# Expert output product of two steps at once with key_out stationary, and the inputs' product moved to the even steps

## The chip, the cores and the metric

The kernel runs on one core of one Trainium2 chip. The metric is the device time of one execution in microseconds, lower is better. The kernel before was timed in three runs: 504.47, 506.57 and 508.84 us, median 506.57 us. The profiled execution took 506.19 us, of which 504.4 us lie between its first and its last instruction (the span).

Five engines work side by side, each in the order of its own program: PE (matmuls; its loads of the stationary operand are listed apart, as PEld), DVE (vector work), ACT (activation functions and copies), POOL (GpSimd) and SP (which starts the transfers). They wait for each other by semaphores. A wait holds everything that stands behind it on its engine.

## The reference, cut to what matters

Two layers over 4 x 1024 tokens of 128 features. The first is a gated recurrence with a layer norm; it is done before the part that the change touches. The second is a feed-forward layer that picks its experts by product keys:

```python
xn = (x - mu) * rsqrt(var + BN_EPS) * gamma + beta          # over all tokens
q = (xn @ w_q.T).reshape(b, n, 2, h, kd).transpose(2, 0, 1, 3, 4)
sim = einsum('pbnhd,hkpd->pbnhk', q, keys)                  # 2 halves x 8 heads x 32 keys
s, i = top_k(sim, 8)                                        # in each half
scores, pk = top_k(s[0][..., :, None] + s[1][..., None, :], 8)
idx = take_along_axis(all_idx, pk, axis=-1)                 # 8 heads x 8 of 1024 experts
o = einsum('bnd,bnhkd->bnhk', inputs, key_in[idx])
o = gelu(o) * softmax(scores)
return einsum('bnhk,bnhkd->bnd', o, key_out[idx])
```

The result is added to the layer's input and normed (layer norm) once more. There are 1024 experts, and `key_in` and `key_out` are 1024 x 128.

## The kernel before, in words

No row of `key_in` or `key_out` is gathered. For each token the kernel builds a dense row of 1024 weights (zero where an expert is not picked), computes the products of the token with all 1024 rows of `key_in`, applies GELU, multiplies by the weights, and multiplies the 1024 numbers by `key_out`. The 4096 tokens go in 16 steps of 256 (`NS`, m = 0 to 15), or 8 pairs of steps, here called quads, of 512 (`NCH`, q = 0 to 7). The experts are laid out as 64 x 16: 64 on partitions, j = 0 to 15 along the free dimension. The two 64-partition halves of the array (e = 0, 1) hold different tokens of a step.

The parts, by the names of the functions:

- `scores(m)` (PE, L943): the similarities of a step; `sims_out`, `normed` (ACT, L416, L408) serve it. DVE finds the greatest eight and their indices (`greatest` L662, `indices` L671), then of the sums (`top_sums` L678), and packs and picks codes (`pack` L685, `pick` L711). `pick(m-1)` stands in DVE's step m, and its second half waits for `high_copied(m-1)` (ACT, L437).
- `lists_turned(m)` (PE, L951) turns the picked codes and weights; `lists_out` (ACT, L452) copies them back to SBUF.
- `hots_of(m, hf)` (DVE, L739, L742, L746) makes one-hot vectors of half a step.
- `scatter(m, hf)` (PE, L966): 256 tiny matmuls of 16 columns which make the dense weights; `p_out(m, hf)` (ACT, L461) copies these out of PSUM.
- `experts_in(q)` (PE, L976): the product of 512 tokens with `key_in`, in 8 groups of 4 matmuls of 256 columns; `gelus(q)` (ACT, L469) applies GELU to each group. There are two PSUM banks for the groups, so the third group waits for the first GELU.
- `weigh(m, hf)` (POOL, L307; for the last step DVE, L848): GELU times weight, into `gl`.
- `experts_out(m)` (PE, L992): 32 matmuls of f32. Stationary is `gl` (64 experts x 128 tokens), moving is `key_out` (`ko`, 64 x 128). The sums come out with tokens on partitions, as the residual needs them.
- `residual(q)` (DVE, L756 to L766) adds and takes the statistics of a quad, `spread2` (ACT, L477), `scales` (DVE, L771, L773) and `norm_out` (ACT, L483) finish it, and SP stores it. For the last quad this is done by halves: `last_residual` (L821 to L829), `last_scales`, `spread2_half`, `norm_out_half` (L497).

The order is written out by hand, one loop over m for each engine. On PE step m is: `lists_turned(m-2)`, `scores(m+1)`, `scatter(m-3, 1)`, `experts_out(m-4)`, in odd steps `experts_in`, then `scatter(m-2, 0)`. On ACT step m is: `p_out(m-3, 0)`, `lists_out(m-2)`, `exps`, `high_copied(m-1)`, `p_out(m-3, 1)`, `gathered` (L432), `low_halves` (L427), `sims_out(m+1)`, `normed(m+2)`, `convert(m-1)` (L447), and then either `gelus` (with `signs`, L442, in between) or `signs` alone. `GELU_STEP` says in which steps the inputs' product and its GELUs stand: 0, 1, 3, 5, ..., 13. After step 15 each engine has its own list of what is left. A matmul of f32 is two records in the trace (16 steps of 32 matmuls make the 1024 records of L992).

## Time and profile before

| | us |
|---|---|
| median of 3 runs (lowest to highest) | 506.57 (504.47 to 508.84) |
| profiled execution | 506.19 |
| its span | 504.4 |
| PE busy in the span | 368.0 (73%) |
| DVE busy | 423.2 (84%) |
| ACT busy | 244.6 (48%) |
| POOL busy | 188.2 (37%) |
| mean granted clock of PE | 0.773 of full |

A busy share is an average over stages. What an engine waited for, and which chain of work ended last, say more of what bounds a stage. "issue" in place of a releaser means that the engine stood still though nothing that the profile shows held it. The granted clock of PE has two levels in the rows, 0.50 (1.2 GHz) and 1.00 (2.4 GHz).

### The profile page before, as it was taken

How to read it: one execution, taken by the hardware profiler on the slowest of the kernel's cores; microseconds unless marked ns; L12 is line 12 of the kernel's file. 1: busy time of each engine (PE TensorE's matmuls, PEld its weight loads, DVE VectorE, ACT ScalarE, POOL GpSimd, SP SyncE). 2: the span in 40 equal slices, each digit the busy share in tenths (PEclk: the TensorE clock that was granted, in tenths of full speed). 3: DMA queues.
4: the chain of work that ended last, by engine and by line, in shares of the span. 5: the costliest groups of instructions: out<-in, count | busy, mean ns of one | idle time of the engine just before them, and what ended most of it. 6: DMA issues, size and time to landing. Idle time of an engine off the chain costs nothing.

```text
span 504.4 us, 24264 instructions
## 1 busy us (share of the span) xinstructions
PE 368.0 (73%) x10097; PEld 276.4 (55%) x10097; DVE 423.2 (84%) x2699; ACT 244.6 (48%) x413; POOL 188.2 (37%) x335
## 2 busy tenths in 40 slices
PE   5999856656657868876978886888788785946565
PEld 3466543322444647474648654765667465845564
DVE  1458986997999899999999989988998999699405
ACT  2898564676253526642644563536443661233004
POOL 1014250442335370727173535433452446414210
PEclk9979967889577698786976696669677967675659
DMA  8800000000000000000000000000000000000001
GB/s 240 182 1 1 2 0 1 1 3 0 4 3 3 4 5 3 4 27 5 2 5 25 4 2 5 26 4 3 4 25 5 3 3 27 3 5 5 25 4 43
DMA packets 7662, 8.96 MB, mean 18 GB/s; under 512 B 896, under 2 KB 6912, under 8 KB 7424
## 3 DMA queue, kind: packets, MB, share of 16 engines
q1 hardware_dynamic: 6976, 7.34, 5.3%
q8 instruction: 79, 1.29, 1.1%
q14 instruction: 31, 0.25, 0.2%
q10 hardware_dynamic: 576, 0.07, 0.1%
HBM read 5.31 MB, written 2.10 MB: 15 GB/s over the span
## 4 chain that ended last, share of the span: by engine, by line
PE 54%; issue 16%; DVE 12%; ACT 6%; ACTq 0%; DVEq 0%
PE psum L992 17%; PE psum L966 17%; PE psum L976 9%; PE psum L943 7%; DVE idx L671 3%; DVE vals L662 2%; ACT L469 1%; DVE picked L711 1%; PE psum L951 1%; PE psum L935 1%; ACT arena L469 1%; DVE arena L742 1%; DVE top L678 1%; DVE arena L746 1%; ACT sims L416 1%
## 5 line engine op out<-in xcount | busy, mean ns | idle before, releaser
L966 PE MATMUL psum<-arena 64*64 64x16 f16 x8192 | 96.6, 183 | 81.1 <-issue 72.3
L966 PEld LDWEIGHTS psum<-arena 64*64 64x64 f16 x8192 | 90.4, 123 | 105.0 <-issue 95.1
L307 POOL TENSOR_TENSOR arena<-arena 128x512 f32<-128x512 f32 x60 | 78.2, 1326 | 49.1 <-DVE arena L746 29.8
L992 PE MATMUL psum<-ko,arena 64*128 64x128 f32 x1024 | 91.1, 356 | 4.5 <-issue 3.5
L992 PEld LDWEIGHTS psum<-ko,arena 64*128 64x128 f32 x1024 | 88.2, 268 | 5.3 <-issue 5.0
L461 ACT ACTIVATE arena<-psum 128x1024 f32<-128x1024 f32 x32 | 32.7, 1023 | 119.5 <-PE psum L966 119.5
L671 DVE FIND_INDEX8 idx<-vals,sims 128x8 uint32<-128x32 f32 x512 | 82.7, 184 | 0.0
L976 PE MATMUL psum<-x1T,trn 128*64 128x256 f32 x512 | 66.0, 415 | 19.7 <-ACT arena L469 19.7
L742 DVE TENSOR_TENSOR arena<-iota,listsT 128x4096 f16<-128x4096 f16 x32 | 74.6, 2333 | 3.6 <-PE psum L966 3.6
L976 PEld LDWEIGHTS psum<-x1T,trn 128*64 128x64 f32 x512 | 35.9, 148 | 48.3 <-ACT arena L469 30.4
L286 POOL TENSOR_SCALAR zscaled<-zinv 128x16 f32<-128x16 f32 x14 | 3.6, 254 | 146.8 <-DVE arena L746 144.9
L943 PE MATMUL psum<-msim,xn 128*128 128x512 f32 x64 | 50.4, 934 | 4.9 <-ACT xn L408 4.9
L662 DVE MAX8 vals<-sims 128x8 f32<-128x32 f32 x512 | 49.0, 175 | 4.2 <-ACT sims L416 4.2
L711 DVE MAX8 picked<-words 128x8 f32<-128x20 f32 x512 | 43.3, 166 | 7.9 <-ACT words L437 5.4
L469 ACT ACTIVATE arena<-psum 128x512 f32<-128x512 f32 x64 | 37.4, 597 | 18.7 <-PE psum L976 18.6
L746 DVE TENSOR_TENSOR arena<-arena,listsT 128x2048 f16<-128x2048 f16 x32 | 40.0, 1249 | 0.0
L671 DVE MATCH_VALUE_LOAD idx<-vals,sims 128x8 f32 x512 | 36.3, 71 | 0.0
L943 PEld LDWEIGHTS psum<-msim,xn 128*128 128x128 f32 x64 | 17.0, 293 | 21.0 <-issue 18.5
L234 POOL TENSOR_TENSOR arena<-arena 128x512 f32<-128x512 f32 x8 | 11.1, 1383 | 45.0 <-ACT arena L373 45.0
L756 DVE TENSOR_TENSOR nat<-psum,x 128x512 f32<-128x512 f32 x7 | 4.8, 692 | 25.0 <-PE psum L992 22.4
L879 PE MATMUL psum<-arena,trn 128*128 128x512 f32 x48 | 23.4, 626 | 0.0
L739 DVE TENSOR_TENSOR arena<-iota,listsT 128x1024 f16<-128x1024 f16 x32 | 21.7, 677 | 0.9 <-ACT listsT L452 0.9
(125 smaller groups left out, 517.2 us busy)
## 6 DMA issues: line engine op xcount, KB each, us to landing
x<-in_L_attn_x_dram SPq DMA_DIRECT2D x8, 256.0 KB, 5.3
out_dram<-nat SPq DMA_DIRECT2D x7, 256.0 KB, 2.5
ko<-in_L_ffn_key_out_dram SPq DMA_DIRECT2D x2, 512.0 KB, 9.0
nat<-in_L_ffn_key_in_dram SPq DMA_DIRECT2D x2, 256.0 KB, 9.5
nat<-in_L_ffn_keys_dram SPq DMA_DIRECT2D x2, 128.0 KB, 5.5
out_dram<-nat SPq DMA_DIRECT2D x2, 128.0 KB, 1.7
nat<-in_L_attn_W_delta_dram SPq DMA_DIRECT2D x1, 64.0 KB, 2.8
nat<-in_L_attn_W_in_dram SPq DMA_DIRECT2D x1, 64.0 KB, 2.8
```

The source lines that it names most:

```text
L307: pool.tensor_tensor(values[:, js], p[:, js], values[:, js], ALU.mult).then_inc(s["a_done"], 1)
L461: act.activation(dst, src, ACT.Copy, scale=1.0 / W_SCALE).then_inc(s["p_evac"], 1)
L469: act.activation(gl[:, (2 * q) % GL:(2 * q) % GL + 2, 2 * r:2 * r + 2, :].rearrange("p m j w -> p j m w"), b_g[r % 2].rearrange("p (j m w) ...
L662: end = dve.max(vals[:, p, t * H + h, :], sims[:, m % 2, t, r, :])
L671: end = dve.max_index(idx[:, p, t * H + h, :], vals[:, p, t * H + h, :], sims[:, m % 2, t, r, :])
L711: end = dve.max(picked[:, w, r, :], words[:, w, r, :])
L742: dve.tensor_tensor(hotx[:, at], iota[:, 0:NI].unsqueeze(1).to_broadcast([P, 32, NI, 2]), spread(0, NI), ALU.is_equal)
L746: dve.tensor_tensor(hotw[:, :, at].rearrange("p w g j s -> p w (g j s)"), hoty[:, at].rearrange("p g j s -> p (g j s)").unsqueeze(1).to_br ...
L943: pe.matmul(b_sim[t], xn[:, t], msim[:, :], start=True, stop=True).then_inc(s["sim_mm"], 1)
L966: end = pe.matmul(psum[64 * e:64 * e + 64, at:at + NJ], hotx[rows, g, :, e], hotw[rows, part, g, :, e], start=(part == 0), stop=(part == 1))
L976: end = pe.matmul(b_g[r % 2][64 * e:64 * e + 64, b * SW:(b + 1) * SW], trn[:, 9 + r, 64 * b:64 * b + 64], tokens[:, e], start=True, stop=True)
L992: end = pe.matmul(y_base(m)[:, e, m % 2], gl[rows, m % GL, j, :], ko[rows, j, :], start=(j == 0), stop=(j == NJ - 1))
```

## The change

1. `experts_out` of two steps becomes `quad_out(q)`: `key_out` is now stationary (64 experts x 128 features) and `gl` of both steps moves (64 x 256 tokens). That is 32 matmuls of 256 columns for a quad in place of 64 of 128 columns. The sums come out with features on partitions.
2. So `y_out(q)` (ACT) copies them to SBUF (128 x 512), and `turn_back(q)` (PE) turns them by four 128x128 transposes of f32. `residual(q)` reads the turned sums.
3. `quad_out(m//2-2)` stands in odd steps m from 5, `turn_back` in the even step behind it. `experts_in` and `gelus` move to the even steps (`GELU_STEP` 0, 2, ..., 14). `residual` moves from odd to even steps and `scales` and `norm_out` from even to odd.
4. The last quad (steps 14 and 15) keeps `experts_out`. Behind step 15 the order is new: `quad_out(6)` stands in two parts around `lists_turned(15)`, `residual(5)` moves behind all `hots_of`, `high_copied(15)` moves behind `p_out(13, 1)`, and `spread2` of the seventh quad moves behind the last `p_out`.

```diff
-    GELU_STEP = (0,) + tuple(range(1, NS - 2, 2))
+    GELU_STEP = tuple(range(0, NS, 2))
...
+        yT = trn[:, 0:4, :].rearrange("d (e m) w -> d e m w", e=2)
...
+        def y_quad(q):
+
+            return y_other if q == NCH - 2 else y2
+
+        def y_turned(q):
+            return bank(4 if q == NCH - 2 else 6).rearrange("p (n d) -> p n d", n=CH)
...
-            pool.wait_ge(s["hot_done"], 2 * NS - 3)
+            pool.wait_ge(s["hot_done"], 2 * NS - 4)
             for hf in range(2):
                 weigh(NS - 3, hf)
+            pool.wait_ge(s["hot_done"], 2 * NS - 3)
+            weigh(NS - 2, 0)
             pool.wait_ge(s["hot_done"], 2 * NS)
-            for hf in range(2):
-                weigh(NS - 2, hf)
+            weigh(NS - 2, 1)
...
             def gelus(q):
-                wait(act, "y2_mm", q * 2 - 4)
+                wait(act, "yt_mm", q - 2)
...
+            def y_out(q):
+                wait(act, "yt_mm", q + 1)
+                wait(act, "y2_mm", q)
+                act.activation(yT, y_quad(q), ACT.Copy).then_inc(s["yt_evac"], 1)
...
+                if m == NS - 1:
+                    y_out(NCH - 3)
                 if m >= 1:
                     convert(m - 1)
...
-                if m >= 5 and m % 2:
-                    spread2(m // 2 - 2)
+                if 5 <= m < NS - 1 and m % 2:
+                    y_out(m // 2 - 2)
                 if m >= 6 and m % 2 == 0:
+                    spread2(m // 2 - 3)
+                if m >= 7 and m % 2:
                     norm_out(m // 2 - 3)
             p_out(NS - 3, 0)
+            p_out(NS - 3, 1)
             high_copied(NS - 1)
-            p_out(NS - 3, 1)
+            p_out(NS - 2, 0)
             convert(NS - 1)
             lists_out(NS - 1)
-            p_out(NS - 2, 0)
-            norm_out(NCH - 3)
+            y_out(NCH - 2)
             p_out(NS - 2, 1)
             p_out(NS - 1, 0)
+            spread2(NCH - 3)
+            p_out(NS - 1, 1)
+            norm_out(NCH - 3)
             spread2(NCH - 2)
-            p_out(NS - 1, 1)
             norm_out(NCH - 2)
...
             def residual(q):
                 wait(dve, "out_done", q)
-                wait(dve, "y2_mm", q * 2 + 2)
-                if q == NCH - 3:
-                    dve.wait_ge(s["lists_evac"], NS - 1)
...
-                    if m >= 5 and m % 2:
-                        residual(m // 2 - 2)
                     if m >= 6 and m % 2 == 0:
+                        residual(m // 2 - 3)
+                    if m >= 7 and m % 2:
                         scales(m // 2 - 3)
...
-            residual(NCH - 2)
+            residual(NCH - 3)
             dve.wait_ge(s["gelu_done"], NCH * JR)
             for hf in range(2):
                 if hf == 1:
-                    scales(NCH - 2)
+                    scales(NCH - 3)
...
+            residual(NCH - 2)
+            scales(NCH - 2)
...
+            def quad_out(q, first=0, last=NJ):
                 if first == 0:
+                    if q == NCH - 2:
                         pe.wait_ge(s["gelu_done"], NCH * JR)
+                    else:
+                        wait(pe, "zf_done", q)
+                at = 2 * q % GL
                 for j in range(first, last):
+                    wait(pe, "a_done", (2 * q + 1) * 4 + 3 + j // JR)
+                    for e in range(2):
+                        rows = slice(64 * e, 64 * e + 64)
+                        end = pe.matmul(y_quad(q)[:, e], ko[rows, j, :], gl[rows, at:at + 2, j, :],
+                                        start=(j == 0), stop=(j == NJ - 1))
+                if last == NJ:
+                    end.then_inc(s["yt_mm"], 1)
+
+            def turn_back(q):
+                pe.wait_ge(s["yt_evac"], q + 1)
+                for m in range(2):
+                    for e in range(2):
+                        end = pe.transpose(y_turned(q)[:, 2 * m + e], yT[:, e, m], ident[:, :])
+                end.then_inc(s["y2_mm"], 1)
...
+                if m >= 6 and m % 2 == 0:
+                    turn_back(m // 2 - 3)
                 if m >= 3:
                     scatter(m - 3, 1)
-                if m >= 4:
-                    wait(pe, "lists_evac", m - 1)
-                    experts_out(m - 4)
+                if m >= 5 and m % 2:
+                    pe.wait_ge(s["lists_evac"], m - 1)
+                    quad_out(m // 2 - 2)
                 if m in GELU_STEP:
                     experts_in(GELU_STEP.index(m))
                 if m == NS - 1:
-                    experts_out(NS - 4)
+                    turn_back(NCH - 3)
                     lists_turned(NS - 2)
                 if m >= 2:
                     scatter(m - 2, 0)
             scatter(NS - 3, 1)
             scatter(NS - 2, 0)
+            quad_out(NCH - 2, 0, JR)
             lists_turned(NS - 1)
-            experts_out(NS - 3, 0, 10)
+            quad_out(NCH - 2, JR)
             scatter(NS - 2, 1)
             scatter(NS - 1, 0)
             scatter(NS - 1, 1)
-            experts_out(NS - 3, 10)
+            turn_back(NCH - 2)
             pe.wait_ge(s["lists_evac"], NS)
             experts_out(NS - 2)
             experts_out(NS - 1)
```

How the instructions stand on PE in two steps in the middle, before (L951 lists_turned, L943 scores, L966 scatter, L992 experts_out, L976 experts_in; the second five rows are an odd step):

```order
L951 MATMUL psum<-ident,lists 128x128 x4
L943 MATMUL psum<-msim,xn 128x512 x2
L966 MATMUL psum<-arena 64x16 x256
L992 MATMUL psum<-ko,arena 128x128 x32
L966 MATMUL psum<-arena 64x16 x256
L951 MATMUL psum<-ident,lists 128x128 x4
L943 MATMUL psum<-msim,xn 128x512 x2
L966 MATMUL psum<-arena 64x16 x256
L992 MATMUL psum<-ko,arena 128x128 x32
L976 MATMUL psum<-x1T,trn 64x256 x32
L966 MATMUL psum<-arena 64x16 x256
```

And with the change (L969 lists_turned, L961 scores, L1018 turn_back, L984 scatter, L994 experts_in, L1009 quad_out; an even step first):

```order
L969 MATMUL psum<-ident,lists 128x128 x4
L961 MATMUL psum<-msim,xn 128x512 x2
L1018 MATMUL psum<-ident,trn 128x128 x4
L984 MATMUL psum<-arena 64x16 x256
L994 MATMUL psum<-x1T,trn 64x256 x32
L984 MATMUL psum<-arena 64x16 x256
L969 MATMUL psum<-ident,lists 128x128 x4
L961 MATMUL psum<-msim,xn 128x512 x2
L984 MATMUL psum<-arena 64x16 x256
L1009 MATMUL psum<-arena,ko 128x256 x32
L984 MATMUL psum<-arena 64x16 x256
```

Each step now has one long product between its two scatters, and the inputs' product follows directly behind a scatter.

On ACT an even step with the change reads as follows (L472 p_out, L463 lists_out, L433 exps, L448 high_copied, L443 gathered, L438 low_halves, L427 sims_out, L419 normed, L458 convert, L480 the GELUs, L453 signs):

```order
L472 ACTIVATE arena<-psum 128x32x32
L443 ACTIVATE exk<-picked 128x2x128
L438 ACTIVATE words<-ex 128x640
L427 ACTIVATE sims<-psum 128x512 x2
L419 ACTIVATE xn<-x1T,bsc 128x256
L458 ACTIVATE lists<-codes 128x256
L480 ACT_TABLE_LOAD
L480 ACTIVATE arena<-psum 128x2x2x128 x2
L453 ACTIVATE sgn<-above 128x320
L480 ACTIVATE arena<-psum 128x2x2x128 x6
```

The same ten rows stand in an odd step before; what moved is what PE does beside them.

## Rows read from the trace of the kernel before

**Rows 1.** The page: the chain of work that ended last, by engine.

```profile
PE 54%; issue 16%; DVE 12%; ACT 6%; ACTq 0%; DVEq 0%
```

**Rows 2.** Waits of PE and of DVE, 160 to 421.25 us (us, times, longest).

```profile
PE psum L966 <- issue: 44.5, 23, 2.8
PE psum L976 <- ACT arena L469: 5.9, 5, 1.2
...
DVE nat L756 <- PE psum L992: 7.6, 5, 3.2
```

**Rows 3.** Windows: length, then busy time (instructions) of each engine, granted clock.

```profile
182.58:421.25 238.67, 188.21 (x6168) 145.04 (x6161) 226.44 (x1594) 119.28 (x199) 107.24 (x200) 0.78 0.03 9
370.38:417.70 47.32, 37.02 (x1188) 28.54 (x1180) 45.10 (x322) 23.36 (x39) 21.72 (x40) 0.78 0.03 9
```

**Rows 4.** Groups of PE, 182.58 to 421.25 us (busy, mean ns | idle before).

```profile
L992 PE MATMUL psum<-ko,arena 64*128 64x128 f32 x640 | 59.6, 368 | 2.4 <-issue 2.4
```

**Rows 5.** Timeline of PE, step 13 (start us, us, what) [idle before].

```profile
382.90 6.54 PE L992 MATMUL psum<-ko,arena 64*128 64x128 f32 x64
389.37 1.95 PE L976 MATMUL psum<-x1T,trn 128*64 128x256 f32 x16
392.49 5.51 PE L976 MATMUL psum<-x1T,trn 128*64 128x256 f32 x48 [1.17 <-ACT arena L469]
```

**Rows 6.** Timeline of ACT, the same step.

```profile
383.00 1.02 ACT L461 ACTIVATE arena<-psum 128x1024 f32<-128x1024 f32 x1 [2.12 <-PE psum L966]
...
386.52 0.42 ACT L447 ACTIVATE lists<-codes 128x256 f16<-128x256 uint16 x1
390.55 1.28 ACT L469 ACT_TABLE_LOAD   x1 [3.60 <-PE psum L976]
391.84 1.08 ACT L469 ACTIVATE arena<-psum 128x512 f32<-128x512 f32 x2
```

**Rows 7.** Timeline of PE, step 3.

```profile
143.37 3.35 PE L976 MATMUL psum<-x1T,trn 128*64 128x256 f32 x16
150.19 6.92 PE L976 MATMUL psum<-x1T,trn 128*64 128x256 f32 x48 [3.47 <-ACT arena L469]
```

**Rows 8.** Windows, instructions of L992 alone.

```profile
361.30:368.10 6.80, 4.91 (x46) 4.91 (x48) 0.50 0.02 5
495.40:499.40 4.00, 3.84 (x64) 3.68 (x64) 1.00 0.19 66
```

**Rows 9.** Timeline of PE and windows, 74.6 to 81.4 us.

```profile
75.25 2.82 PE L935 MATMUL psum<-ident,x 128*128 128x128 f32 x12 [0.26 <-DVE x L628]
...
74.60:78.00 3.40, 3.14 (x14) 2.42 (x12) 2.62 (x7) 1.96 (x4) 0.00 (x0) 0.50 0.00 0
78.00:81.40 3.40, 0.07 (x1) 0.00 (x0) 2.29 (x7) 1.31 (x3) 0.00 (x0) 1.00 0.00 0
```

**Rows 10.** Timeline of DVE and of PE, step 2.

```profile
122.39 1.39 DVE L711 MAX8 picked<-words 128x8 f32<-128x20 f32 x16 [2.58 <-ACT words L437]
...
128.24 2.94 PE L966 MATMUL psum<-arena 64*64 64x16 f16 x203 [7.14 <-DVE arena L746]
```

**Rows 11.** Timeline of PE, behind step 14.

```profile
430.99 9.86 PE L992 MATMUL psum<-ko,arena 64*128 64x128 f32 x125 [1.04 <-issue]
...
452.00 1.89 PE L966 MATMUL psum<-arena 64*64 64x16 f16 x128 [2.11 <-issue]
455.74 2.01 PE L966 MATMUL psum<-arena 64*64 64x16 f16 x128 [1.85 <-issue]
...
463.53 4.19 PE L992 MATMUL psum<-ko,arena 64*128 64x128 f32 x40
...
487.72 6.73 PE L992 MATMUL psum<-ko,arena 64*128 64x128 f32 x88
495.45 3.84 PE L992 MATMUL psum<-ko,arena 64*128 64x128 f32 x64 [1.01 <-DVE arena L848]
```

**Rows 12.** Timeline of ACT, near the end.

```profile
493.02 1.00 ACT L461 ACTIVATE arena<-psum 128x1024 f32<-128x1024 f32 x1
```

More of the change, by code:

```diff
@@ L157, in seqffn_kernel @@
             "p e (m d) -> p e m d", m=2)
+        y_last = psum[:, 2 * 512:4 * 512].rearrange("p (e w) -> p e w", e=2)[:, :, 256:512].rearrange(
+            "p e (m d) -> p e m d", m=2)
+        yT = trn[:, 0:4, :].rearrange("d (e m) w -> d e m w", e=2)
         names = """iota_done ld_w ld_wout ld_keys ld_experts ld_rest ld_x0 ld_x1 ld_x2 ld_x3 ld_x4 ld_x5 ld_x6 ld_x7 c_ident c_iota
@@ L166, in seqffn_kernel @@
             wk_done whi_done wlo_done conv_done lists_mm lists_evac hoty_done hot_done
-            p_mm p_evac g_mm gelu_done a_done a_tail y2_mm zf_done st2_done mv2_done sd2 rstd2_done nmr2_done
+            p_mm p_evac g_mm gelu_done a_done a_tail yt_mm yt_evac y2_mm zf_done st2_done mv2_done sd2 rstd2_done nmr2_done
             out_done stored""".split()
@@ L173, in p_base @@
             return 0 if m * 2 + hf in (2 * NS - 5, 2 * NS - 3, 2 * NS - 1) else b_p
+        def y_quad(q):
+            return y_other if q == NCH - 2 else y2
+        def y_turned(q):
+            return bank(4 if q == NCH - 2 else 6).rearrange("p (n d) -> p n d", n=CH)
         def y_base(m):
-            return y_other if m in (NS - 4, NS - 3, NS - 1) else y2
+            return y_last if m == NS - 1 else y2
         W_GROUPS = ((0, 4), (4, 5), (5, 9), (9, 13), (13, 17))
@@ L752, in residual @@
                 wait(dve, "out_done", q)
-                wait(dve, "y2_mm", q * 2 + 2)
-                if q == NCH - 3:
-                    dve.wait_ge(s["lists_evac"], NS - 1)
-                dve.tensor_tensor(zf.rearrange("p (m e) d -> p m e d", e=2),
-                                  y_base(2 * q).rearrange("p e m d -> p m e d"),
-                                  x1[:, q * CH:(q + 1) * CH, :].rearrange("p (m e) d -> p m e d", e=2),
-                                  ALU.add).then_inc(s["zf_done"], 1)
+                wait(dve, "y2_mm", q + 1)
+                dve.tensor_tensor(zf, y_turned(q), x1[:, q * CH:(q + 1) * CH, :], ALU.add).then_inc(s["zf_done"], 1)
                 wait(dve, "zf_done", q + 1)
@@ L812, in _ @@
             hots_of(NS - 2, 1)
-            scales(NCH - 3)
             for hf in range(2):
@@ L819, in last_residual @@
                 dve.wait_ge(s["out_done"], NCH - 1)
-                dve.wait_ge(s["y2_mm"], NS - 1 + u)
+                dve.wait_ge(s["y2_mm"], NCH + u)
                 dve.tensor_tensor(zf[:, n, :], y_base(NS - 2 + u)[:, :, u], x1[:, T - 4 + 2 * u:T - 2 + 2 * u, :],
@@ L948, in lists_turned @@
                 wait(pe, "lists_evac", m)
-                wait(pe, "zf_done", NCH - 3 if m == NS - 2 else m // 2 - 1)
+                wait(pe, "yt_evac", m // 2 - 1)
                 for f in range(4):
@@ L978, in experts_in, with experts_out @@
                     end.then_inc(s["g_mm"], 1)
-            def experts_out(m, first=0, last=NJ):
+            def quad_out(q, first=0, last=NJ):
                 if first == 0:
-                    wait(pe, "zf_done", {NS - 4: 0, NS - 3: 0, NS - 1: NCH - 1}.get(m, m // 2 if m < NS - 4 else NCH - 2))
-                    if m == NS - 4:
+                    if q == NCH - 2:
                         pe.wait_ge(s["gelu_done"], NCH * JR)
+                    else:
+                        wait(pe, "zf_done", q)
+                at = 2 * q % GL
                 for j in range(first, last):
+                    wait(pe, "a_done", (2 * q + 1) * 4 + 3 + j // JR)
[11 more added lines that the diff above has]
+                end.then_inc(s["y2_mm"], 1)
+            def experts_out(m):
+                if m == NS - 1:
+                    pe.wait_ge(s["p_evac"], 2 * NS - 1)
+                else:
+                    pe.wait_ge(s["zf_done"], NCH - 2)
+                for j in range(NJ):
                     if m < NS - 1:
@@ L993, in experts_out @@
                                         start=(j == 0), stop=(j == NJ - 1))
-                if last == NJ:
-                    end.then_inc(s["y2_mm"], 1)
+                end.then_inc(s["y2_mm"], 1)
             scores(0)
```

## The prediction

> **What bounds the kernel now.** I read the page's chain first, then the waits, then stretches of the timeline. In the chain PE holds 54% and "issue" 16%, DVE only 12% [rows 1], although DVE is the engine with the largest busy share. The waits of steps 5 to 14 say why [rows 2]: PE waited for nobody but ACT, 5.9 us in 5 places, each ahead of the third group of the inputs' product. The rest of its idle time is "issue" in the scatters, stops between two runs of about 128 tiny matmuls. DVE waited 7.6 us for PE, at the residual. Step 5 begins on PE at 182.58 us and step 15 at 421.25, so five pairs of steps take 238.67 us [rows 3], 47.7 us a pair, and all of it is PE's own work and issue. DVE's own need is smaller: 45.1 us busy in a pair of 47.3 [rows 3]. So a microsecond that PE gets or loses in these steps counts in full, until PE needs less than some 46 us a pair.
>
> **The output product.** In ten steps L992 was busy 59.6 us for 640 records [rows 4], 5.96 us a step. Its speed hangs on the granted clock: 46 records in 4.91 us at 0.50, which is 107 ns each, and 64 in 3.84 us at 1.00, 60 ns each [rows 8]. A mean step of 5.96 us is thus about 4.8 us at the low clock and 1.2 us at the high one. The new product has 64 records of 256 columns for two steps. For that width the nearest rows are L976's: 16 records in 3.35 us, 209 ns, at the low clock [rows 7], and 48 in 5.51 us, 115 ns, at the high one [rows 5]. So the cost goes with the columns, which stay the same, and what can be won is a few ns of 60 for each record and one of two slow starts. With 4.8 us low (23 records) and 41 records at 115 ns the quad takes 9.5 us where two steps took 11.9. That is -2.4 us a pair. Bounds: 7.4 us all high, 13.4 us all low.
>
> The Trainium skill (TensorE: Matmul & The Clock Gate, Back-to-back issue gap) gives sustained spacings of about 81 ns a matmul at 128 columns and 131 at 512, set by matmul and weight load together. By that page a quad would take about 6.3 us, an estimate at 98 ns between the two. Rows 5 and 8 disagree; the case stands below as rival B, with a price from rows.
>
> **The turn back.** Four transposes of f32: 12 of them took 2.82 us at the low clock [rows 9], so 0.9 us a pair on PE's path (0.5 to 1.7). ACT's copy, 0.6 us, ends while PE scatters.
>
> **The inputs' product moves directly behind a scatter.** This is the term that decides. PE can do two of the eight groups (16 records) and then waits for the first GELU. ACT must first do what stands ahead of it: the copy L461, which cannot start before `scatter(m-3, 1)` ends, and behind it L432, L427, L416, L408, L447. In step 13 the scatter ended at 382.9; ACT ran this list from 383.00 to 386.94 [rows 6], beside the 6.54 us of L992 [rows 5], and was idle when the inputs' product began at 389.37. What was left was the table load of 1.28 us and a GELU of 0.6, and PE waited 1.17 us. With the change no output product stands there in even steps. The inputs' product begins as the scatter ends, and its third group cannot start before 4.0 + 1.3 + 0.6 = 6.0 us. The trace has this very case: in step 3 the output product had not begun, and PE started L976 at 143.37 and its third group at 150.19, 6.8 us later, after 3.47 us of idleness [rows 7]. The 48 records left took 6.92 us there, since the clock had fallen, against 5.51 us. So 6.0 + 6.9 = 12.9 us in place of 8.6 (389.37 to the end at 398.0): +4.3 us. Bounds: 6.0 + 5.5 = 11.5, and 6.8 + 10.0 (48 records at 209 ns) = 16.8.
>
> The sum of a pair is -2.4 + 0.9 + 4.3 = +2.8 us; five pairs give +14.0. Step 14 has no `normed` (L408) on ACT, which takes off 0.6: **+13.4**. DVE is then late next, never the bound: its residual will find the sums ready, and it waits instead for `high_copied`, which stands behind PE's scatter and two copies on ACT. POOL's products are ready a step earlier and stay hidden.
>
> **Up to step 5.** The inputs' product of quad 1 moves from step 1 to 2. DVE gets back the 2.58 us that it waited for ACT in step 2, but PE must finish that product before the first scatter, which now starts at 128.24 after 7.14 us of idleness [rows 10]. DVE's pick, which ended at 123.8, then ends at 121.2; ACT's list behind it takes 3 us and reaches those GELUs at about 124.2 us, the third group starts at 126, and 7 us later the scatter: about 5 us later than now, 1.4 of it given back by fewer issue stops. Step 4 loses the 6.0 us of `experts_out(0)`, step 3 its inputs' product, and two scatters stand back to back there, the second at 3.75 us per 128 matmuls (452.00 to 455.74 [rows 11]) and not 5 us in all: +2.6. Quad 2 costs 12.9 for 13.7. Sum 3.8 - 6.0 + 2.6 - 0.8 = **-0.5** (-4 to +3).
>
> **Step 15.** The 128 records of L992, 11.6 us with the stop in them [rows 11] (125 of them 9.86 us, 1.04 of issue ahead) become a quad of 9.5, the same issue ahead of it, 0.7 for ACT's copy, on which PE now waits, and 0.9 for the turn: **+0.5**.
>
> **Behind step 15.** Six scatters stand here, and each 128 matmuls take 3.75 us, of which 1.9 are work [rows 11]. Before, 40 records of L992 (4.19 us, at the low clock) lay in between; with the change it is all of quad 6. After three starved scatters the clock is low, so the first half costs 6.7 us, the second 3.7, with one half microsecond between them: 10.9 less 4.6, **+6.3** (+3.5 to +9.5). `high_copied(15)` behind `p_out(13, 1)` makes DVE's last picks some 5 us later; the one-hots of step 15 are then still ready before the scatter that needs them, because quad 6 stands in front: nothing. `residual(5)` behind the one-hots: nothing, DVE idled 14 us there.
>
> **From the last scatter to the end.** Now the last copy ran at 493.02 [rows 12], 5 us after the last scatter, held by `spread2`, and the last 64 records began at 495.45 after 88 records (24 of step 13) and 1.01 us of waiting [rows 11], ending at 499.3. With the change there are 0.9 us of turning, 64 records with a slow start (4.9) and 64 at 3.84, with the copy and DVE's product done beside them: 9.7 for 11.5, **-1.8**.
>
> In 74.6 to 78.0 us PE ran 12 transposes at clock 0.50, and the next stretch had 1.00 [rows 9], so a turn does not keep the clock down. The Trainium skill (TensorE: Matmul & The Clock Gate, PE-mode transpose) says that transposes do not count as PE activity for the clock. By that, step 14's product would run at the low clock and this term would be about 0; the trace disagrees.
>
> **Sum.** 13.4 - 0.5 + 0.5 + 6.3 - 1.8 = +17.9. The profiled execution took 506.19 us (span 504.4), 0.4 below the median, which changes nothing. 506.2 + 17.9 = 524.1, so I say **524 us**.
>
> **Rivals.**
> A. *The other side: ACT is in time and DVE becomes the bound.* It decides at one point: whether the first GELU ends within 3.1 us of the start of the inputs' product, as now (389.37 to 392.49 [rows 5]). Then a pair changes by -2.4 + 0.9 = -1.5 and meets DVE's need, five times -1.5; with quads at the high clock the term behind step 15 falls to 2.8. Sum -7.5 - 0.5 + 0 + 2.8 - 1.8 = -7: 499 us. For it speaks that ACT is busy only 48%; against it rows 6 and 7: its list starts with a copy that waits for the scatter. 10%.
> B. *A record costs the same whatever its width*, so that a quad takes as long as a step does now, 6.0 us. A pair is then -5.9 + 0.9 + 4.3 = -0.7, step 15 -3.0, behind it +1.4: 506.2 - 3.5 - 0.6 - 0.5 - 3.0 + 1.4 - 1.8 = 498 us. Against it: 115 ns for 256 columns and 60 for 128. 5%.
> C. *The wait comes, but the clock rises earlier* in the longer products: half the low time gives 8.5 for a quad and 12.3 for the inputs' product, +1.1 a pair and +4.3 behind step 15, 513 us; no low time at all gives 500 (a pair -4.5 + 0.5 + 2.9). Taken as 508. 13%.
> D. *The clock stays low longer*, since the new idle stretch of 3 us stands ahead of each rise: a quad 11, the inputs' product 14, a turn 1.5: +6.0 a pair, +8.5 behind step 15: 506.2 + 29.4 - 0.5 + 2 + 8.5 - 1 = 545 us at most; taken as 541. 8%.
>
> The forecast has 64%; with the bounds of its terms it spans 514 to 535. The range leaves out A and B and the top of D: **507 to 540**. What a measurement of this kernel can tell from no change is about 1%, 5 us. Faster by more than that: A and a part of B, 0.12. Within it: C's lower half and the rest of B, 0.13. Slower: 0.75.
>
> **What would show it.** In the changed kernel's profile the inputs' product should wait some 2.5 to 3.5 us for ACT in each even step from 4 on, a pair of steps should take 50.5 us, the quads 9 to 10 us for 64 records, and DVE should wait for ACT's copies at its picks and no longer at L756's place. If the wait stays at 1.2 us, A is right; if quads take 6 us, B; if issue stops in the scatters get shorter or longer by more than 1 us a pair, the sum misses a term I took as unchanged.

## The result and the profile after

The changed kernel took 517.85 us (median of 10 runs, 511.77 to 522.9) beside 508.34 us of the kernel before on the same chip (10 runs, 504.47 to 512.03): a ratio of 1.0142, 95% interval 1.0087 to 1.0198. A second measurement of the unchanged file gave 514.96 beside 504.23 us, 1.0238 (1.0155 to 1.0321). The medians are of all executions and the ratios leave out those more than 1.5% above the fastest of their kernel, so a ratio isn't the quotient of its two medians. So it is slower, by 7 to 12 us. I had forecast +17.9 us; both intervals end below that. The profiled execution took 517.7 us, 11.5 more than that of before (spans 515.8 and 504.4 us). Run f1_after_again gave a second profile of the unchanged file, with a span of 513.7 us; it shows how far two executions of one program differ.

The page of the changed kernel, first the chain (of before in [rows 1]), then groups of PE (busy, mean ns | idle before, releaser). L984 is the scatter, L994 the inputs' product, L1009 the quads' output product:

```profile
PE 52%; issue 17%; DVE 11%; ACT 7%; ACTq 0%; DVEq 0%
...
L984 PE MATMUL psum<-arena 64*64 64x16 f16 x8192 | 98.4, 185 | 77.4 <-issue 75.4
...
L994 PE MATMUL psum<-x1T,trn 128*64 128x256 f32 x512 | 81.1, 482 | 27.6 <-ACT arena L480 27.2
...
L1009 PE MATMUL psum<-arena,ko 64*128 64x256 f32 x448 | 67.1, 467 | 0.0
```

PE lost share to "issue" and ACT. Windows of the trace after (length, then busy time of PE, PEld, DVE, ACT, POOL, granted clock): steps 5 to 14, step 15, the scatters behind it, the end.

```profile
182.56:430.58 248.02, 194.26 (x5865) 137.60 (x5861) 234.19 (x1639) 119.84 (x200) 112.79 (x200) 0.75 0.03 8
430.58:449.94 19.36, 15.39 (x337) 12.82 (x333) 9.78 (x34) 6.56 (x9) 8.11 (x11) 0.65 0.01 3
449.94:500.13 50.19, 29.75 (x1607) 26.79 (x1605) 29.88 (x67) 11.14 (x17) 12.28 (x8) 0.65 0.03 9
500.13:515.80 15.67, 10.56 (x137) 10.04 (x132) 6.48 (x26) 6.85 (x16) 0.00 (x0) 0.82 0.16 52
```

and of before, from step 15 on:

```profile
421.25:441.10 19.85, 15.21 (x394) 14.32 (x393) 16.09 (x118) 4.80 (x7) 10.77 (x17) 0.66 0.02 4
441.10:487.80 46.70, 25.66 (x1584) 24.21 (x1582) 29.00 (x67) 10.54 (x16) 12.45 (x8) 0.60 0.03 10
487.80:504.40 16.60, 10.49 (x152) 10.13 (x152) 7.41 (x27) 5.20 (x12) 0.00 (x0) 0.90 0.10 34
```

Step 5 begins on PE at 182.56, as before (182.58). The five pairs take 248.02 us for 238.67 [rows 3], +9.35; step 15 19.36 for 19.85 (-0.5); behind it 50.2 for 46.7 (+3.5); the end 15.7 for 16.6 (-0.9). Groups of PE in the five pairs, first of the changed kernel:

```profile
L984 PE MATMUL psum<-arena 64*64 64x16 f16 x5125 | 58.4, 181 | 42.4 <-issue 42.4
L994 PE MATMUL psum<-x1T,trn 128*64 128x256 f32 x320 | 53.2, 500 | 11.3 <-ACT arena L480 10.9 <-issue 0.4
L1009 PE MATMUL psum<-arena,ko 64*128 64x256 f32 x320 | 47.5, 465 | 0.0
L961 PE MATMUL psum<-msim,xn 128*128 128x512 f32 x40 | 31.3, 928 | 0.0
L969 PE MATMUL psum<-ident,lists 128*128 128x128 f16 x40 | 5.1, 266 | 0.0
L1018 PE MATMUL psum<-ident,trn 128*128 128x128 f32 x20 | 4.4, 360 | 0.0
```

and of the kernel before, whose L992 stands in [rows 4]:

```profile
L966 PE MATMUL psum<-arena 64*64 64x16 f16 x5128 | 56.8, 180 | 40.1 <-issue 40.1
L976 PE MATMUL psum<-x1T,trn 128*64 128x256 f32 x320 | 37.3, 386 | 5.9 <-ACT arena L469 5.9
L943 PE MATMUL psum<-msim,xn 128*128 128x512 f32 x40 | 34.0, 1002 | 0.0
L951 PE MATMUL psum<-ident,lists 128*128 128x128 f16 x40 | 5.6, 289 | 2.1 <-issue 2.1
```

The output product gave back 14.5 us (59.6 + 2.4 of a stop ahead of it, now 47.5), the inputs' product took 21.3 (37.3 + 5.9, now 53.2 + 11.3), the turns 4.4. The place where PE waits, in step 10 of the changed kernel, timeline of PE:

```profile
311.56 0.50 PE L984 MATMUL psum<-arena 64*64 64x16 f16 x21 [2.54 <-issue]
311.99 3.68 PE L994 MATMUL psum<-x1T,trn 128*64 128x256 f32 x16
318.00 7.13 PE L994 MATMUL psum<-x1T,trn 128*64 128x256 f32 x48 [2.33 <-ACT arena L480]
325.06 1.60 PE L984 MATMUL psum<-arena 64*64 64x16 f16 x171
329.29 1.35 PE L984 MATMUL psum<-arena 64*64 64x16 f16 x85 [2.62 <-issue]
```

and of ACT:

```profile
312.11 1.02 ACT L472 ACTIVATE arena<-psum 128x1024 f32<-128x1024 f32 x1 [5.84 <-PE psum L984]
...
315.62 0.42 ACT L458 ACTIVATE lists<-codes 128x256 f16<-128x256 uint16 x1
316.06 1.28 ACT L480 ACT_TABLE_LOAD   x1
317.35 1.09 ACT L480 ACTIVATE arena<-psum 128x512 f32<-128x512 f32 x2
```

ACT stood idle 5.84 us for the scatter's last matmul, then ran six functions of its list (`p_out` to `convert`) and the table load ahead of the first GELU, and PE's third group began 6.0 us after the product had. The granted clock for L994 alone, by windows (length, PE busy, PEld busy, clock): 0.50 ahead of the wait, 0.50 for the first 16 records behind it, 1.00 for the rest. In the kernel before, [rows 5] showed 1.95 us where 3.68 stand here. The low clock behind the wait has exceptions: in four of the five even steps the last 48 records took 7.1 to 8.1 us, in step 8, behind a wait of 1.65 us, 5.51; in f1's step 6 they took 5.51 us behind a wait of 2.33.

```profile
312.00:315.40 3.40, 3.40 (x16) 1.70 (x16) 0.50 0.02 5
318.10:321.20 3.10, 3.10 (x16) 1.77 (x18) 0.50 0.00 0
321.40:325.00 3.60, 3.60 (x34) 1.87 (x30) 1.00 0.01 2
```

### The profile page after: what moved, and what is told of

It reads as the page before. It is cut to its first block, busy times and chain, and to the rows that moved or that the text cites. A ratio compares the mean times of both kernels' runs of the same rounds, so it can differ in the third digit from the quotient of the medians.

```text
span 515.8 us, 23431 instructions
## 1 busy us (share of the span) xinstructions
PE 374.9 (73%) x9677; PEld 263.1 (51%) x9677; DVE 428.1 (83%) x2699; ACT 248.2 (48%) x420; POOL 191.5 (37%) x335
## 3 DMA queue, kind: packets, MB, share of 16 engines
q8 instruction: 76, 1.25, 1.0%
## 4 chain that ended last, share of the span: by engine, by line
PE 52%; issue 17%; DVE 11%; ACT 7%; ACTq 0%; DVEq 0%
PE psum L984 17%; PE psum L1009 13%; PE psum L994 10%; PE psum L961 7%; DVE idx L693 4%; DVE vals L684 2%; PE psum L1034 2%; DVE picked L733 2%; ACT sims L427 2%; ACT L480 1%; PE psum L969 1%; PE psum L1018 1%; DVE top L700 1%; PE psum L953 1%; ACT arena L480 1%
## 5 line engine op out<-in xcount | busy, mean ns | idle before, releaser
L984 PE MATMUL psum<-arena 64*64 64x16 f16 x8192 | 98.4, 185 | 77.4 <-issue 75.4
L984 PEld LDWEIGHTS psum<-arena 64*64 64x64 f16 x8192 | 92.2, 125 | 96.7 <-issue 94.2
L994 PE MATMUL psum<-x1T,trn 128*64 128x256 f32 x512 | 81.1, 482 | 27.6 <-ACT arena L480 27.2
L472 ACT ACTIVATE arena<-psum 128x1024 f32<-128x1024 f32 x32 | 32.8, 1025 | 134.1 <-PE psum L984 134.1
L994 PEld LDWEIGHTS psum<-x1T,trn 128*64 128x64 f32 x512 | 42.3, 173 | 65.5 <-ACT arena L480 38.6
L1009 PE MATMUL psum<-arena,ko 64*128 64x256 f32 x448 | 67.1, 467 | 0.0
L1009 PEld LDWEIGHTS psum<-arena,ko 64*128 64x128 f32 x448 | 55.0, 239 | 9.1 <-issue 0.3
L961 PE MATMUL psum<-msim,xn 128*128 128x512 f32 x64 | 51.6, 953 | 4.9 <-ACT xn L419 4.9
L480 ACT ACTIVATE arena<-psum 128x512 f32<-128x512 f32 x64 | 37.4, 597 | 25.2 <-PE psum L994 25.1
L768 DVE TENSOR_TENSOR arena<-arena,listsT 128x2048 f16<-128x2048 f16 x32 | 40.1, 1252 | 0.0
L693 DVE MATCH_VALUE_LOAD idx<-vals,sims 128x8 f32 x512 | 37.3, 73 | 0.0
L961 PEld LDWEIGHTS psum<-msim,xn 128*128 128x128 f32 x64 | 16.9, 292 | 21.3 <-issue 18.5
L897 PE MATMUL psum<-arena,trn 128*128 128x512 f32 x48 | 24.6, 653 | 1.7 <-ACT arena L387 1.7
L700 DVE MAX8 top<-cand 128x8 f32<-128x20 f32 x256 | 21.9, 165 | 0.0
```

The lines of the kernel that those rows point to most:

```text
L472: act.activation(dst, src, ACT.Copy, scale=1.0 / W_SCALE).then_inc(s["p_evac"], 1)
L480: act.activation(gl[:, (2 * q) % GL:(2 * q) % GL + 2, 2 * r:2 * r + 2, :].rearrange("p m j w -> p j m w"), b_g[r % 2].rearrange("p (j m w) ...
L693: end = dve.max_index(idx[:, p, t * H + h, :], vals[:, p, t * H + h, :], sims[:, m % 2, t, r, :])
L768: dve.tensor_tensor(hotw[:, :, at].rearrange("p w g j s -> p w (g j s)"), hoty[:, at].rearrange("p g j s -> p (g j s)").unsqueeze(1).to_br ...
L961: pe.matmul(b_sim[t], xn[:, t], msim[:, :], start=True, stop=True).then_inc(s["sim_mm"], 1)
L984: end = pe.matmul(psum[64 * e:64 * e + 64, at:at + NJ], hotx[rows, g, :, e], hotw[rows, part, g, :, e], start=(part == 0), stop=(part == 1))
```

## The experiments

"Before" stands for the kernel before on the same chip, and every ratio is to it, with its 95% interval.

**Is it ACT's wait (theory W)?** Run e1_copy_behind moves ACT's copy behind `convert` in even steps, so that the list ahead of it runs while PE still scatters:

```diff
-                if 3 <= m < NS - 1:
+                if 3 <= m < NS - 1 and m % 2 == 1:
                     p_out(m - 3, 1)
...
                     convert(m - 1)
...
+                if 3 <= m < NS - 1 and m % 2 == 0:
+                    p_out(m - 3, 1)
```

> The changed kernel with one thing moved: in even steps ACT's copy p_out(m-3, 1) stands behind gathered, low_halves, sims_out, normed and convert in place of ahead of them. Theory W (the inputs' product stands directly behind a scatter, and PE waits while ACT does its list, which the copy holds back): only the copy, the table load and one GELU are left, 1.0 + 1.3 + 0.6 = 2.9 us behind the scatter, PE's wait in steps 6 to 14 falls from 1.7 to 2.8 us to below 1, the product from 12.9 to 9 to 10 us, a pair of steps from 49.6 to 46 or 47, where DVE becomes the bound; total 500 to 505 us. Rival R (the loss is that a whole quad of the output product, its turn and its copy stand behind step 15 and in each pair): nothing changes, 518 us.

Measured 501.04 beside 505.43 us, 0.9892 (0.981 to 0.9973). Steps 5 to 14 fell to 237.94 us, though the profile is of the longest of its four executions (span 505.1 us), and the third group waited a third of a microsecond; timeline of PE, step 10:

```profile
313.91 3.68 PE L996 MATMUL psum<-x1T,trn 128*64 128x256 f32 x16
317.92 6.31 PE L996 MATMUL psum<-x1T,trn 128*64 128x256 f32 x48 [0.33 <-ACT arena L480]
```

Everything the change lost, and 1% more, hung on what ACT did ahead of one GELU. W holds and R (518 us) doesn't. A pair took 47.6 us, not the 46 to 47 I expected, and the five products took 9.7 to 12.6 us, 10.6 in the mean, where I had said 9 to 10.

**The inputs' product by itself.** e2_inputs_odd puts it back into odd steps in the changed kernel, e3_before_even puts it into even steps in the kernel before:

```diff
-    GELU_STEP = tuple(range(0, NS, 2))
+    GELU_STEP = (0,) + tuple(range(1, NS - 2, 2))
```

(e3 has the two lines the other way round, in the kernel before.)

> The changed kernel with the inputs' product and GELUs in the steps of the kernel before (0, 1, 3, ..., 13), so that in odd steps it follows the quad of the output product. Theory W: the wait for ACT is 1.2 us again, the product 8.6 us, a pair 47.7 - 2.5 + 0.8 = 46.0 of PE's work, DVE's 46 beside it; total 502 to 506 us. If the uneven steps make DVE wait for its picks (rival U, uneven steps): pairs of 48 us and 510 us. Rival R: 518 us.

Measured 516.88 us, 1.0223 (1.0146 to 1.0301). That is R's number (518), not W's (502 to 506), though what W says of the product is there: it waits 1.17 us for ACT, 1.45 once, and takes 8.6. Quad and inputs' product in one step make odd steps of 28 to 32 us beside even ones of 18 to 21, and other waits take its place. Waits of PE, 182 to 432 us (us, times, longest):

```profile
PE psum L969 <- issue: 8.5, 4, 2.9
PE psum L984 <- DVE arena L768: 5.0, 2, 3.3
PE psum L984 <- ACT arena L472: 3.4, 3, 1.1
```

The kernel before doesn't wait for DVE or for ACT's copies in these steps. So lists and one-hots come late: this is the reading of the rows, and R isn't excluded by this run, only by e1.

> The kernel before with the inputs' product in even steps (0, 2, ..., 14), where experts_out(m-4) still stands ahead of it. Theory W: what costs is not the even step but that nothing stands between scatter and inputs' product; steps 6 on as before, only steps 2 to 4 and 14 differ: 505 to 511 us. Rival P (even steps are the wrong ones, whatever stands ahead): 515 us or more.

Measured 519.17 us, 1.0275 (1.0192 to 1.0358). W missed by 8 us; it is P's number. The product waited for ACT no more than before (1.17 us, five times); the loss is elsewhere. Waits of PE and DVE in the five pairs of that run (181.56 to 435.75 us); DVE's was 7.6 us before [rows 2]:

```profile
PE psum L951 <- POOL lists L297: 16.8, 5, 4.0
...
DVE nat L756 <- PE psum L992: 19.9, 5, 4.9
```

DVE stood in the residual for the output product of the long step, and its `hots_of` and so POOL's lists came late. Run g2_before_even_residual tests that: in e3, `residual` stands behind `hots_of(m-2, 1)` in odd steps.

```diff
-                    if m >= 5 and m % 2:
-                        residual(m // 2 - 2)
...
                     hots_of(m - 2, 1)
+                    if m >= 5 and m % 2:
+                        residual(m // 2 - 2)
```

> The kernel before with the inputs' product in even steps (as the run before_even, which was 14 us slower than before), and with VectorE's residual of an odd step put behind the hot matrices of that step instead of ahead of them. Theory V (that run lost its time by VectorE, which stood in the residual up to 4.9 us for the output product of the long step ahead of it, and made the pair's hot matrices and with them GpSimd's lists late, 16.8 us of TensorE's waits in five steps): the waits for the lists go and the time comes back to 503 to 510 us, a ratio of 1.00 to 1.01. Rival P (an even step that holds the product is too long by itself, whatever the order on VectorE): 516 to 521 us, a ratio of 1.022 to 1.03.

Measured 501.21 us, 0.9913 (0.9865 to 0.9961), better than either number. PE's wait for POOL's lists is gone from its waits. So P falls, and in e3 it was the order on DVE that cost the time, in the changed kernel the order on ACT. Even steps cost little or nothing by themselves. A small cost can't be excluded: what the later residual alone gives the kernel before wasn't measured (together with the table of the next runs it went from 0.9875 to 0.9813, with intervals that overlap).

**The table load.** A GELU of one column (into a new tile `scr`) at the head of `gelus` makes the load start before PE's first group is there, where ACT is idle.

```diff
+                act.activation(scr[:, :], eps[:, :], ACT.Gelu)
```

> The changed kernel with a GELU of one column on ACT ahead of the GELUs, so that the table load of 1.28 us does not wait for the first group. Theory W: ACT comes to its GELUs 4 us after the product began, so the load stands behind its list anyway; nothing changes, 516 to 520 us. Rival T (it is the table load that PE waits for): 1.3 us in each of seven products, 509 us.

> The kernel before with a GELU of one column on ACT ahead of each group of GELUs, so that the table load runs while ACT waits. Theory W rests on PE having no slack in the kernel before: the 1.17 us that PE waits in five places (and parts of three more) go, PE's third group starts 1.3 us earlier, and the total falls by 5 to 8 us, 1.0 to 1.6%. If PE had slack or the time came back as issue stops or a low clock: under 2 us.

In the changed kernel (e4): 512.02 us, 1.0157 (1.0058 to 1.0255), no difference from the changed kernel's 1.0142 and 1.0238 that can be told. ACT is not idle there, so the load stays in line between L459 and the GELU (312.72 to 314.00 in step 10), and the wait is still 2.42 us. In the kernel before (f3): 497.56 us, 0.9875 (0.9827 to 0.9924), -6.3 us, and PE's wait in the product is gone. That is 5 x 1.17 us and a little more: in these steps PE had no slack, as the prediction assumed. With the copy behind as well (f4), and with the product in odd steps (g4):

> The changed kernel with both: the copy p_out(m-3, 1) behind convert in even steps, and the one-column GELU ahead of the GELUs. Theory W: now ACT idles before the first group, so the table load can hide; but the load stands behind the copy, which ends 1.0 us behind the scatter, so the third group starts at 2.9 us at the earliest, and PE's own two groups take 2.0 to 3.7: the table is worth 0 to 1 us a pair, 0 to 5 us less than the kernel with the copy moved alone (0.989 of the kernel before).

> The changed kernel with the inputs' product in odd steps, as in the kernel before, and the one-column Gelu ahead of the copies. With the product in odd steps alone it stood at a ratio of 1.022. Theory U (odd steps of 31 us beside even ones of 19, and the lists and copies that come late for the short ones, cost it the time, not ScalarE's table): at most 2 us gained, 1.016 to 1.024. Rival T (ScalarE's words come late by the table load, as in the kernel before, where the early table gave 1.25%): 5 us or more gained, 1.012 or less.

f4 took 500.46 us, 0.9926 (0.9885 to 0.9967), no gain over e1's 0.9892. g4 took 508.49 us, 1.0065 (1.0025 to 1.0104), rival T's number and not U's: the table was worth 1.6% there. That the rest is the uneven steps isn't shown.

**The end.** f2_old_tail restores `experts_out` for steps 12 and 13, with PE's order of before from step 15 on and most of ACT's (`residual(5)` and `spread2` stay where the change put them); f1_after_again is the changed kernel unchanged, beside it.

```diff
-            quad_out(NCH - 2, 0, JR)
...
-            quad_out(NCH - 2, JR)
+            experts_out(NS - 3, 0, 10)
...
-            turn_back(NCH - 2)
+            experts_out(NS - 3, 10)
```

> The changed kernel once more, as the mark for the next run on the same chip. Theory W and all others: 1.0 to 2.0% slower than the kernel before, as measured.

> The changed kernel with quads 0 to 5 as changed, but steps 12 and 13 done by experts_out as in the kernel before: step 12 in step 15, step 13 in two parts (10 and 6 of 16 j) behind it, and high_copied(15) ahead of p_out(13, 1). Theory of the sum (the work of PE counts wherever it stands, so that the whole quad behind step 15 only costs there what it saved ahead): behind step 15 47 us in place of 50.2, but step 15 some 6 us longer, total 0 to 2 us slower than the changed kernel. Rival T (the whole quad behind step 15 is a loss of its own): total 3 to 6 us faster than the changed kernel.

513.92 us, 1.0226 (1.0153 to 1.03), for f2 and 514.96, 1.0238, for f1. From step 15 on f2's profile takes 82.2 us, the two of the changed kernel 85.2 and 83.0. The new end costs nothing that these runs can tell; a difference of 3 us either way would not show in the intervals.

**What the wait costs beside its length.** g1_fill_wait issues the second group three times, so that PE computes through the wait; h1_fill_late does it with the sixth (r of 5).

```diff
+                    for _ in range(3 if r == 1 and q >= 2 else 1):
```

> The changed kernel, whose inputs' product issues the 64 matmuls of its second group (r of 1) three times over from step 4 on, into the same tiles with the same operands, so that TensorE works in the 1.7 to 2.8 us in which it otherwise stands still for ScalarE's copy in every even step. Nothing is left out. Theory W (the loss of the changed kernel is this wait and the low clock that follows it: a group of the product takes 7.1 us behind it and 5.5 us ahead of it): the extra matmuls take the place of the wait, the groups behind them run at the high clock, and each of the even steps is 1 to 1.5 us shorter, 5 to 8 us in all, so some 506 us where the changed kernel has about 514, a ratio of 1.002 to 1.01 to the kernel before. Rival C (the wait costs its own length and nothing more; the clock comes back by itself or is given by something else): no gain, a ratio of 1.016 or more, and the groups behind stay at 7 us.

> The changed kernel, whose inputs' product issues the 8 matmuls of its sixth group (r of 5) three times over, 16 more in each product from step 4 on, where TensorE doesn't wait for ScalarE. (In the run fill_wait the same 16 stood in the second group, ahead of the wait; the text on it said 64, which is the whole product.) Theory F (what gained there was that the matmuls stood in the idle stretch, so that the clock did not fall and the 48 behind it took 5.5 us and not 7.1): here the idle stretch of 1.7 to 2.8 us and the slow group stay and 16 x 115 ns = 1.8 us or more are added in each of six products, so 5 to 12 us slower than the changed kernel, a ratio of 1.025 to 1.045. Rival G (more work on TensorE anywhere in an even step keeps the clock up for what follows): as fill_wait, 0.985 to 1.00.

g1 took 499.44 us, 0.9875 (0.9818 to 0.9931): 96 records more (48 matmuls), and some 15 us less than the changed kernel, twice what I expected. h1 took 521.08 us, 1.0299 (1.022 to 1.0377), which is within F's range and clear of the first measurement of the changed kernel (up to 1.0198), but not of the second (up to 1.0321). (A count in g1's expectation is wrong: a group has 8 records, so 16 are added.) The five pairs of g1, windows, then groups, and the timeline of step 10:

```profile
182.15:414.32 232.17, 191.93 (x5946) 137.46 (x5941) 228.14 (x1607) 120.57 (x200) 109.61 (x200) 0.81 0.03 8
```

```profile
L995 PE MATMUL psum<-x1T,trn 128*64 128x256 f32 x400 | 56.1, 445 | 1.6 <-ACT arena L480 1.6
L984 PE MATMUL psum<-arena 64*64 64x16 f16 x5125 | 53.4, 177 | 38.6 <-issue 38.6
```

```profile
306.45 11.52 PE L995 MATMUL psum<-x1T,trn 128*64 128x256 f32 x80
317.90 2.14 PE L984 MATMUL psum<-arena 64*64 64x16 f16 x235
```

80 records ran in 11.52 us where 64 with the wait took 13.14 (311.99 to 325.13), since PE did not stand still and the clock rose 5.0 us after the product began (at about 311.4 us; in the changed kernel at about 321.3, 9.3 us after). What is left at 115 ns a record is 57 records of g1 and 33 of the changed kernel, so some 23 ran at the low clock and not some 31. That is -6.8 us over five pairs (56.1 + 1.6 for 53.2 + 11.3), the size I expected; against the second profile of the changed kernel (f1: 55.7 + 11.1) it is -9.1. The other large part is in the scatters, 8.8 us less by the first profile (5.0 of work, 3.8 of stops), but only 4.3 less by the second: f1's scatters, with no matmul added, took 56.2 + 40.1 = 96.3 us where the first profile has 100.8. The groups of h1:

```profile
L995 PE MATMUL psum<-x1T,trn 128*64 128x256 f32 x400 | 63.6, 488 | 11.1 <-ACT arena L480 11.1
L984 PE MATMUL psum<-arena 64*64 64x16 f16 x5129 | 54.6, 178 | 41.2 <-issue 41.2
```

The product took 10.2 us more than in the first profile, and the scatters 95.8 us, as in f1. So this profile doesn't show that matmuls added where nothing waits do anything for the scatters. With the matmuls in the second group the scatters took 92.0 (g1), 93.9 (h2) and 90.9 us (h4, below), and in six traces with the order of the changed kernel that don't have them there (the two profiles, e1, e4, f2, f4) 95.6 to 100.8. The last runs put the matmuls where there is less to fill:

> The kernel before with the early table and the later residual (ratio 0.9813; its inputs' product runs without a stop, 64 matmuls in 7.3 us) and with the 16 extra matmuls in it. Theory F (extra matmuls pay only where TensorE stands still and the clock falls; here nothing is to fill): 16 x 115 ns = 1.8 us in each of six products, 6 to 11 us slower than without them, a ratio of 0.994 to 1.004. Rival G (extra work keeps the clock up): 0.975 to 0.985.

> The kernel before with a one-column Gelu ahead of each GELU step's copies, so that ScalarE's table is there early (a run with this alone had a ratio of 0.9875), and with VectorE's residual of an odd step put behind the hot matrices. Theory V (what VectorE waits for in the residual, 6.8 us in all in that run, stands in the way of the lists): 0 to 5 us less than with the table alone, a ratio of 0.978 to 0.9875. Rival (the residual frees the buffers that the output product of the next step needs, so that a later residual holds up TensorE instead): 0.99 or more.

> The changed kernel with ScalarE's copy behind the product, the early table (together 0.9926, with a wait of 0 to 2.5 us left in the product, and first groups that still ran at the low clock, 16 matmuls in 3.7 us) and the 16 extra matmuls in the second group. Theory F: there is little to fill, so the extra matmuls cost more than they give, 0 to 8 us slower than without them, a ratio of 0.993 to 1.008. Rival G (they lift the clock for the groups behind them, whatever the wait): 0.98 to 0.99.

> The changed kernel with the 16 matmuls in the wait (fill_wait, ratio 0.9875) and the one-column Gelu that loads ScalarE's table early (alone it moved nothing, 1.0157 beside 1.014 to 1.024 of the changed kernel). Theory F (the table load only shortened a wait that still let the clock fall; with the wait filled, the 0.3 to 0.7 us that is left of it goes too): 0 to 4 us less than fill_wait, a ratio of 0.978 to 0.987. Rival: the early table does nothing in an even step, 0.985 to 0.992.

g3, the kernel before with the table and the later residual, took 497.43 us, 0.9813 (0.9761 to 0.9865). Its product runs without a stop at the high clock. With the extra matmuls (h3) it took 499.36 us, 0.991 (0.9875 to 0.9945); steps 5 to 14 went from 230.77 to 238.04 us. Timeline of PE, step 9, of g3 and then of h3:

```profile
290.73 7.30 PE L978 MATMUL psum<-x1T,trn 128*64 128x256 f32 x64
```

```profile
288.75 9.02 PE L979 MATMUL psum<-x1T,trn 128*64 128x256 f32 x80
```

That is F's sign. By the ratios it is some 5 us where F said 6 to 11, by the medians 2, by the profiles of steps 5 to 14 7. h4 took 498.17 us, 0.9801 (0.9713 to 0.9888), G's number; but its profiled run was as long as f4's (spans 498.3 and 498.1 us), and its five pairs took 233.5 us for f4's 230.5. The ratios say a gain, the traces a small loss: this one stays open. h2 took 501.14 us, 0.9911 (0.9871 to 0.9951), the rival's number: the one-column GELU does nothing where ACT is not idle, as in e4.

g3 and h4 are the fastest, both below either kernel. Which of the two is faster can't be told.

## Why the prediction was right or wrong

**Direction and mechanism: right.** The inputs' product waits 1.65 to 2.83 us for ACT in each even step (I said 2.5 to 3.5), takes 11.5 to 14.1 us, 12.9 in the mean (53.2 + 11.3 over five; I said 12.9), and costs +21.3 us over five pairs (I said 21.5 less 0.6). The turns cost 4.4 (4.5). A quad took 8.8 to 9.8 us in these steps (9.5). DVE no longer waits at the residual in these steps, but 8.4 us for ACT's copies at its picks, as forecast. e1 shows that the ACT list is the cause, as [rows 6, 7] said. Rival A (ACT in time) didn't come about by itself; e1 brings it about, and gave 501 us where A had 499.

**Size: too large, +17.9 for +11.4 between the spans.** The terms in the prediction's order, in us, beside both profiles of the changed kernel:

| term | forecast | first profile | f1 |
|---|---|---|---|
| up to step 5 | -0.5 | 0.0 | +0.4 |
| five pairs | +13.4 | +9.35 | +9.0 |
| step 15 | +0.5 | -0.5 | -0.3 |
| behind step 15 | +6.3 | +3.5 | +2.2 |
| the end | -1.8 | -0.9 | -2.0 |
| sum | +17.9 | +11.4 | +9.3 |

Two steps of the prediction failed, and in both the larger part is work that I took as unchanged and put at nothing:

- *The sum of a pair*, +13.4 for +9.35. What I had priced came out: the quads' own work -12.1 (59.6 to 47.5; I said -12.0), the turns +4.4, the inputs' product with its wait for ACT +20.9 (and 0.4 for a stop), together +13.2; in f1 +13.3. What failed is the rest of the pair, at nothing in my sum: it gave back 3.9 us (4.3 in f1). The stops for "issue" went from 44.6 to 42.8 us (42.1 in f1; the 2.4 us ahead of L992 [rows 4] are one of them), and the groups overlapped by 0.5 us more (0.8). The other parts aren't the same in both profiles: similarities -2.7 (0.0 in f1), scatters' work +1.6 (-0.6), lists -0.5 (-0.3). The text named the stops as what would break the sum, but with no price, and why they shrank stays open.
- *Behind step 15*, +6.3 for +3.5. The quad with the lists in it took 9.7 us for the 4.6 of before, +5.1 for +6.3: its first half took 5.8 us, not 6.7. The scatters around it, which I took as unchanged, were 1.6 us shorter than before (40.5 for 42.1 us; 38.9 in f1). f2, which has no such quad there, is no slower and not clearly faster, so I should have asked what the scatters give back when longer work stands between them.

The other terms are small. *Up to step 5* the forecast also has a slip: 3.8 - 6.0 + 2.6 - 0.8 is -0.4. In *step 15* the stop of 1.04 us ahead of L992 [rows 11], which I had kept, fell away. *The end* differs by 1.1 us between two executions of one file: the last 128 records took 9.5 us, not 8.7, and 8.5 in f1.

**The base.** The profiled run of before, 506.19, agreed with the median of the three runs shown, but the median of ten was 508.34. Between medians the difference is 9.5 us, by the first ratio 7.2, by the second 12. So of the 11 us by which 17.9 exceeds 7.2 some 4 are sampling and 6.4 are mine, by the first profile.

**Rival B and the skill's figure.** By the Trainium skill (TensorE: Matmul & The Clock Gate, Back-to-back issue gap) I worked out about 6.3 us for a quad, an estimate. The trace has 9.4 to 9.8 us for 64 records from step 7 on; the measurement decides. C's upper value, 513 us, was the nearest case in time; that is luck, since the clock rose no earlier in the products.

## What to carry to other kernels

Before moving a matmul product to a place directly behind another engine's input, list what the engine that serves it must still do, and move that list first; here one copy in another place was worth 3% and the reason for the whole loss. The price of a wait on PE is its length and, in four of five steps here, the low clock of the work behind it: a wait that can't be removed may be worth filling, while the same work where nothing waits cost time in two runs (h1, clear against one of two measurements, and h3) and left a third open (h4). Two wait sites that look alike (e3 and the changed kernel) had different engines behind them; read which engine holds the order, not how long the step is. And before a group that got shorter is explained, look at a second profile of the same file: the scatters of two executions differed by 4.5 us here.

## What the runs showed of the hardware

- Work that changes nothing made the kernel some 15 us faster (g1) where it stood in an idle stretch of 1.7 to 2.8 us, and 3 to 6 us slower 4 groups later (h1, by the two medians of the changed kernel). 6.8 to 9.1 us of the gain are the stretch and the slow records behind it; the 8.8 or 4.3 us in the scatters (by which profile of the changed kernel one takes) stay unexplained.
- The scatter's stops for "issue" stand at fixed places of PE's program. Count PE's records of whatever kind, each with its weight load, from one stop to the next: in all 18 traces, from 183 us on, they are 126 to 128, 254 to 256 or 381 to 384 (once 509), apart from stops ahead of `lists_turned` in e2 and g4. So the places lie 128 records apart, and at some of them PE doesn't stop: 473 such places, and at 460 of them longer matmuls stand among the 128 records ahead. In step 10 of the changed kernel above, 21 + 64 + 171 records lie between the stops of 2.54 and 2.62 us. Behind the first five quads the tiny matmuls up to the next stop number 172, 147, 249, 224 and 198 in both profiles of the changed kernel, and in e1, e4 and f4. That instructions come in blocks, fetched ahead while longer matmuls run, would explain this; no run here tests it.
- These rows don't show that an unfilled or filled wait in front moves a stop; the number of records in front does. Behind the 80 records of g1 235 tiny matmuls ran and then came a stop of 2.01 us; behind the 80 of h1, where the wait isn't filled, 235 as well, and 2.34. Timeline of PE in h1, step 10:

```profile
333.06 2.13 PE L984 MATMUL psum<-arena 64*64 64x16 f16 x235
337.54 0.50 PE L984 MATMUL psum<-arena 64*64 64x16 f16 x21 [2.34 <-issue]
```

- ACT's table load of 1.28 us is hidden by a one-column activation of 0.2 us if ACT is idle ahead of it (f3, 1.25%), and not if it isn't (e4; in h2 the ratio shows no gain over g1).
